# Both Fourier transforms of a fused sequence layer as unsplit fp32 products

**Profiler page.** How to read it: one execution, slowest core, us unless ns; L and a number is a source line. 1 busy time by engine, 2 the same in 40 slices (tenths; PEclk the granted TensorE clock), 3 DMA queues, 4 the chain that set the end, 5 groups by cost and what they waited for, 6 DMA issues and landing times. The chain is left out here.

```text
span 194.6 us, 3928 instructions
## 1 busy us (share of the span) xinstructions
PE 183.1 (94%) x1314; PEld 169.8 (87%) x1314; DVE 166.0 (85%) x360; ACT 132.9 (68%) x297; POOL 65.9 (34%) x88
## 2 busy tenths in 40 slices
PE   7999799996999999999999999999999999999980
PEld 7878268775999999999999999999999989999980
DVE  0379999999999999899989998999989999886263
ACT  3578485565736895798857894889478865954950
POOL 1005057181300383045601491048304540342531
PEclk9999999999999999999999999999999999999996
DMA  5991614000300000130004000300012001001003
GB/s 195 310 338 36 219 54 135 2 2 0 110 1 0 3 0 0 59 108 2 5 0 162 0 3 2 111 0 0 2 44 67 0 3 56 0 3 54 0 2 108
DMA packets 7269, 10.68 MB, mean 55 GB/s; under 512 B 721, under 2 KB 5202, under 8 KB 6994
## 3 DMA queue, kind: packets, MB, share of 16 engines
q1 hardware_dynamic: 7250, 10.44, 16.1%
HBM read 8.34 MB, written 2.10 MB: 54 GB/s over the span
## 5 line engine op out<-in xcount | busy, mean ns | idle before, releaser
L1024 POOL TENSOR_TENSOR h_lo<-h_f,h_hi 128x512 fp32r<-128x512 f32 x16 | 24.7, 1544 | 75.4 <-ACT h_hi L624 75.4
L481 PE MATMUL bank<-w_hi,h_hi 128*128 128x256 f32 x128 | 32.9, 285 | 0.0
L482 PE MATMUL bank<-w_lo,h_hi 128*128 128x256 f32 x128 | 32.4, 281 | 0.0
L741 DVE SCALAR_TENSOR_TENSOR acc<-pad,cols,acc 128x256 f32<-128x256 f32 x64 | 29.2, 528 | 0.5 <-ACT acc L561 0.5
L481 PEld LDWEIGHTS bank<-w_hi,h_hi 128*128 128x128 f32 x128 | 24.1, 188 | 0.1
L482 PEld LDWEIGHTS bank<-w_lo,h_hi 128*128 128x128 f32 x128 | 24.2, 189 | 0.0
L489 PE MATMUL bank<-w_hi,h_lo 128*128 128x256 f32 x128 | 23.5, 287 | 0.5 <-DVE h_lo L868 0.5
L489 PEld LDWEIGHTS bank<-w_hi,h_lo 128*128 128x128 f32 x128 | 18.8, 189 | 1.3 <-DVE h_lo L868 0.8
L769 DVE TENSOR_TENSOR M<-spectrum,H 128x1024 f32<-128x1024 f32 x16 | 19.4, 1213 | 0.0
L561 ACT ACTIVATE acc<-pad,cols 128x256 f32<-128x256 f32 x32 | 17.3, 589 | 0.0
L606 ACT ACTIVATE x1T_hi<-bank 128x512 fp32r<-128x512 f32 x7 | 4.2, 597 | 18.0 <-PE bank L410 18.0
(11 more groups left out here) (151 smaller groups left out, 555.2 us busy)
## 6 DMA issues: line engine op xcount, KB each, us to landing
w_f<-w_in SPq DMA_DIRECT2D x2, 1024.0 KB, 6.3
u_fa<-uT_in SPq DMA_DIRECT2D x4, 256.0 KB, 3.2
u_fb<-uT_in SPq DMA_DIRECT2D x4, 256.0 KB, 3.6
x_fa<-u_in SPq DMA_DIRECT2D x4, 256.0 KB, 2.9
x_fb<-u_in SPq DMA_DIRECT2D x4, 256.0 KB, 3.2
out<-r2a SPq DMA_DIRECT2D x4, 256.0 KB, 2.1
wqkv_f<-wqkvT_in SPq DMA_DIRECT2D x3, 256.0 KB, 3.6
out<-r2b SPq DMA_DIRECT2D x3, 256.0 KB, 2.1
```

Of the source, the lines that this page charges most:

```text
L481: pe.matmul(FFN[t][:, 0, :], h_hi[:, f, ts], w2_hi[:, fs], start=f == 0, stop=False)
L482: last = pe.matmul(FFN[t][:, 0, :], h_hi[:, f, ts], w2_lo[:, fs], start=False, stop=False)
L741: dve.scalar_tensor_tensor(out=a, in0=pad[:, m, e, tap:tap + L], scalar=cols[:, wcol:wcol + 1], in1=a, op0=ALU.mult, op1=ALU.add).then_inc ...
L1024: pool.tensor_tensor(h_lo[:, 2 * g:2 * g + 2, :], h_f[:, POOL_PAIRS.index(g), :, :], h_hi[:, 2 * g:2 * g + 2, :], ALU.subtract).then_inc(h ...
```

**Timings so far.**

| what | value |
|---|---|
| time, median of 3 runs | 196.79 us (196.43 to 196.99) |
| profiled execution: its time, its span | 196.39 us, 194.6 us |
| TensorE matmul (PE) busy | 183.1 us, 94% |
| TensorE weight load (PEld) busy | 169.8 us, 87% |
| VectorE (DVE) busy | 166.0 us, 85% |
| ScalarE (ACT) busy | 132.9 us, 68% |
| GpSimd (POOL) busy | 65.9 us, 34% |
| granted TensorE clock | 0.992 of full speed |

**Computes.**

```python
q = u @ Wq.T + bq;  k = u @ Wk.T + bk;  v = u @ Wv.T + bv      # per sequence, then (channel, position)
q = dwconv3(q);  k = dwconv3(k)                                  # causal, 3 taps, depthwise
kv = k * v
y = irfft(rfft(kv, 512) * rfft(ssm_kernel, 512), 512)[..., :256]   # a long causal convolution
y = (y + kv * D_skip) * q
x = layernorm(x + (y.T @ Wo.T + bo))
score = x @ router_weight + router_bias                          # top-k with k = all positions kept
h = gelu(x @ w1 + b1);  p = (h @ w2 + b2) * sigmoid(score)
out = layernorm(x + p)                                          # p is added where its position was selected
```

**Change tried.**

`FULL_TRANSFORM` becomes 8, so that the transforms of all sequences are plain fp32 products; the split tables shrink to half (the inverse tables' halves go) and the code that split `kvT`'s rest on VectorE, `z` on ScalarE and VectorE, and the table is no longer called. `inverse` now has the spectrum `z` as the stationary operand and the table as the moving one, so that its result has channels in the partitions at once: the copy of `y` and its four transposes go, and `gate_y` reads the result from PSUM, in the bank that the transposes wrote to. The load of two of the three projection weights is issued on ScalarE's queue, the rest stays on SyncE's in another order. The router's gate has two buffers. The order of the steps changes in the loops of all five engines; seven idle products ahead of the first become nine.

```diff
-FULL_QKV, FULL_TRANSFORM, FULL_ATT, FULL_HID = 2, 2, 1, 1
+FULL_QKV, FULL_TRANSFORM, FULL_ATT, FULL_HID = 2, 8, 1, 1
...
-        Y = bank[2]
-        YT = ATT = X1T = bank[3]
+        Y = ATT = X1T = bank[3]
...
             def inverse(s):
-                bank_free((s - 2, r2_ready[1], 1), (s - 1, y_kept, 1))
...
+                bank_free((s - 1, *x1T_read(s - 1)), (0, g1_set, 2))
                 for n in range(2):
-                    pe.wait_ge(z_hi_done[n], s + 1 - FULL_TRANSFORM)
-                    for k, table in enumerate(tab(2 + n)):
-                        pe.matmul(Y[:, :, :], table, z_hi[:, n, :, :], start=n == 0 and k == 0, stop=False)
-                for n in range(2):
-                    pe.wait_ge(z_lo_done[n], s + 1 - FULL_TRANSFORM)
-                    last = pe.matmul(Y[:, :, :], tab(2 + n)[0], z_lo[:, n, :, :], start=False, stop=n == 1)
-                last.then_inc(y_ready, 1)
-
-            def transpose_y(s):
...
+                    pe.wait_ge(z_ready[n], s + 1)
+                    for e, b in ((0, 0), (0, 1), (1, 0), (1, 1)):
+                        last = pe.matmul(Y[:, e, b * P:(b + 1) * P], z[:, n, b, e * P:(e + 1) * P],
+                                         tables[:, (2 + n) * P:(3 + n) * P], start=n == e == b == 0,
+                                         stop=n == e == b == 1)
+                    last.then_inc(z_read[n], 1)
...
-            keep_warm(Y, 7)
+            keep_warm(Y, 9)
             for i in range(-2, 9):
...
+                at(i - 1, down_hi, 1, 2)
+                at(i, transpose_x1)
+                at(i + 2, project, 1)
+                at(i - 1, down_lo, 1, 1)
+                at(i + 2, project, 2)
+                at(i - 1, down_hi, 1, 3)
+                at(i - 1, down_lo, 1, 2)
                 at(i, ffn_up_first)
                 at(i + 1, inverse)
+                at(i - 1, down_lo, 1, 3)
                 at(i, ffn_up, 2)
+                at(i, ffn_up, 3)
+                at(i, down_hi, 0, 0)
                 if i == -2:
                     filters(0)
-                at(i + 1, transpose_y)
-                at(i - 1, down_lo, 0, 3)
-                at(i, ffn_up, 3)
+                at(i + 1, attention_out)
                 at(i + 2, transpose_kv)
                 at(i, down_hi, 1, 0)
-                at(i + 1, attention_out)
-                at(i, down_hi, 0, 0)
-                at(i, down_hi, 1, 1)
                 if i == -2:
                     filters(1)
+                at(i, down_hi, 0, 1)
                 at(i + 2, forward)
-                at(i, down_lo, 1, 0)
                 at(i, down_lo, 0, 0)
...
+            act.dma_start(wqkv_f[:, 0, :], wqkvT[:, 0, :]).then_inc(ld_wqkv[0], 16)
+            act.dma_start(wqkv_f[:, 2, :], wqkvT[:, 2, :]).then_inc(ld_wqkv[2], 16)
...
                 at(i, gelu, 0)
+                at(i, make_gate)
+                at(i, gelu, 1)
...
                 at(i + 2, evacuate, 1)
+                at(i, split_h, 0)
+                at(i, split_h, 1)
+                at(i + 1, split_y2)
+                at(i, gelu, 2)
+                at(i + 3, split_u)
+                at(i, split_h, 2)
+                at(i, gelu, 3)
...
+                at(i, split_h, 3)
...
                 at(i + 2, split_kvT)
```

More of the change, by code:

```diff
@@ L47, in program @@
         tables = sb("tables", [P, 5 * P])
-        tab_hi = sb("tab_hi", [P, 4 * P], f32r)
-        tab_lo = sb("tab_lo", [P, 4 * P], f32r)
+        tab_hi = sb("tab_hi", [P, 2 * P], f32r)
+        tab_lo = sb("tab_lo", [P, 2 * P], f32r)
         ident = tables[:, 4 * P:5 * P]
@@ L92, in program @@
         z = sb("z", [P, 2, NT + 1, D])
-        z_hi = sb("z_hi", [P, 2, NT, D], f32r)
-        z_lo = sb("z_lo", [P, 2, NT, D], f32r)
-        y = sb("y", [P, NT, D])
         y2 = sb("y2", [P, KD, L])
@@ L110, in program @@
         gate_t = sb("gate_t", [P, NT])
-        gate = sb("gate", [P, NT])
+        gate = ring("gate", [P, NT])
         r2 = ring("r2", [P, NT, D])
@@ L164, in program @@
         z_ready = [sem("z_ready_re"), sem("z_ready_im")]
-        z_hi_done, z_lo_done = [sem("z_hi_re"), sem("z_hi_im")], [sem("z_lo_re"), sem("z_lo_im")]
-        y_ready, y_kept, yT_ready, y2_ready = sem("y_ready"), sem("y_kept"), sem("yT_ready"), sem("y2_ready")
+        z_read = [sem("z_read_re"), sem("z_read_im")]
+        y2_ready = sem("y2_ready")
         y2_hi_done, y2_lo_done = sem("y2_hi_done"), sem("y2_lo_done")
@@ L221, in store @@
                 sp.dma_start(out_rows[s], r2[s % 2][:, :, :]).then_inc(stored[s % 2], 16)
-            for i in range(-3, 9):
-                if i == -2:
+            for i in range(-6, 9):
+                at(i, store)
+                if i == -3:
+                    sp.dma_start(w1_f[:, :], w1).then_inc(ld_w1, 16)
+                if i == -5:
+                    sp.dma_start(wqkv_f[:, 1, :], wqkvT[:, 1, :]).then_inc(ld_wqkv[1], 16)
+                at(i + 5, load_x)
+                if i == -5:
                     sp.dma_start(skip[:, :], drow).then_inc(ld_ssm, 16)
                     sp.dma_start(ssm[:, :, :], ssmT).then_inc(ld_ssm, 16)
-                at(i + 3, load_u)
-                if i == -2:
+                if i == -4:
+                    sp.dma_start(rw[:, :], rw_in).then_inc(ld_rw, 16)
+                if i == -5:
                     sp.dma_start(tables[:, :], tables_in).then_inc(ld_tab, 16)
-                at(i - 2, store)
-                if i == -1:
+                at(i + 6, load_u)
+                if i == -4:
                     sp.dma_start(bo[:, 0, :], bo_in).then_inc(ld_bo, 16)
-                if i == -2:
-                    sp.dma_start(w2_f[:, :], w2).then_inc(ld_w2, 16)
                     sp.dma_start(wo_f[:, :], woT).then_inc(ld_wo, 16)
-                if i == 0:
-                    sp.dma_start(w1_f[:, :], w1).then_inc(ld_w1, 16)
+                if i == -6:
+                    sp.dma_start(cols[:, :], cols_in).then_inc(ld_cols, 16)
                 if i == -2:
                     sp.dma_start(b2_rows[:, :], bass.broadcast_tensor_aps(b2, b2_rows[:, :])[0]).then_inc(ld_b2, 16)
[L240 to L248, removed]
+                if i == -5:
+                    sp.dma_start(w2_f[:, :], w2).then_inc(ld_w2, 16)
             for t in range(NT):
@@ L359, in inverse @@
             def inverse(s):
-                bank_free((s - 2, r2_ready[1], 1), (s - 1, y_kept, 1))
-                if s < FULL_TRANSFORM:
-                    for n in range(2):
-                        pe.wait_ge(z_ready[n], s + 1)
-                        last = pe.matmul(Y[:, :, :], tables[:, (2 + n) * P:(3 + n) * P], z[:, n, 0:NT, :],
-                                         start=n == 0, stop=n == 1)
-                    last.then_inc(y_ready, 1)
-                    return
-                for n in range(2):
-                    pe.wait_ge(z_hi_done[n], s + 1 - FULL_TRANSFORM)
-                    for k, table in enumerate(tab(2 + n)):
-                        pe.matmul(Y[:, :, :], table, z_hi[:, n, :, :], start=n == 0 and k == 0, stop=False)
-                for n in range(2):
-                    pe.wait_ge(z_lo_done[n], s + 1 - FULL_TRANSFORM)
-                    last = pe.matmul(Y[:, :, :], tab(2 + n)[0], z_lo[:, n, :, :], start=False, stop=n == 1)
-                last.then_inc(y_ready, 1)
-            def transpose_y(s):
[L378 to L383, removed]
+                bank_free((s - 1, *x1T_read(s - 1)), (0, g1_set, 2))
+                for n in range(2):
+                    pe.wait_ge(z_ready[n], s + 1)
[4 more added lines that the diff above has]
+                    last.then_inc(z_read[n], 1)
             def attention_out(s):
@@ L475, in down_hi @@
                     else:
-                        bank_free((s + 1, y_kept, 1), (s - 1, r2_ready[1], 1))
+                        bank_free((s - 1, r2_ready[1], 1))
                 pe.wait_ge(h_hi_done[g], s + 1)
@@ L496, in _ @@
             pe.wait_ge(zeroed, 1)
-            keep_warm(Y, 7)
+            keep_warm(Y, 9)
             for i in range(-2, 9):
[L499 to L504, removed]
                 at(i - 1, down_hi, 0, 2)
[L506 to L509, removed]
+                at(i - 1, down_lo, 1, 0)
                 at(i - 1, down_lo, 0, 1)
@@ L512, in _ @@
                 at(i - 1, down_lo, 0, 2)
+                at(i - 1, down_hi, 1, 1)
+                at(i + 2, project, 0)
+                at(i - 1, down_lo, 0, 3)
+                at(i - 1, down_hi, 1, 2)
[5 more added lines that the diff above has]
+                at(i - 1, down_lo, 1, 2)
                 at(i, ffn_up_first)
                 at(i + 1, inverse)
+                at(i - 1, down_lo, 1, 3)
                 at(i, ffn_up, 2)
+                at(i, ffn_up, 3)
+                at(i, down_hi, 0, 0)
                 if i == -2:
                     filters(0)
-                at(i + 1, transpose_y)
-                at(i - 1, down_lo, 0, 3)
-                at(i, ffn_up, 3)
```

(192 more changed lines are left out.)

**Estimate beforehand.** TensorE was taken to set the pace in the steady state, busy all 20.00 us between 100 and 120 us. Sum: 196.8 + 2.0 (TensorE's work) - 3.0 (start waits 2.3, load queue 0.7) = 195.8 us, range 192.3 to 199.3.

**Outcome.** New time over old: 1.0285, so slower.

| what | before | after |
|---|---|---|
| time, median of 4 runs each | 196.61 us (196.13 to 196.99) | 202.13 us (201.72 to 202.75) |
| ratio | | 1.0285, 95% interval 1.0244 to 1.0325 |
| span of the profiled execution | 194.6 us | 200.0 us |
| TensorE matmul busy | 183.1 us | 186.9 us |
| VectorE busy | 166.0 us | 160.5 us |

The change made the kernel 2.85% slower. VectorE and ScalarE lost 5.5 and 11.7 us of work, as the diff says they must, and the span grew by 5.4 us.

A forecast was written before the change was run, and what follows sets the result against it.

The forecast's parts named there:

- TensorE gains about 2 us of work: Transforms on TensorE: unsplit forward products add 0.31 us in each of six sequences, +1.9 us; the inverse comes out about even.
- The waits at the start (3.6 us) shrink by about 2.3 us: TensorE's start: without y's copy and transposes and VectorE's splits, about 2.3 of 3.6 us of waits come back.
- A wait costs its length: Unstated assumption about TensorE's waits: the 3.6 us at the start were counted by length, with no term for the clock.
- The second load queue gives 0.7 us: Loads at the start: 0.7 us was expected from a second queue, since the first projections wait on loads.
- The tail stays: End of the kernel: the tail behind the last product was expected to stay, with no gain or loss counted.
- The strongest way to the other side: Forward transform waits 0.5 us for ScalarE's kv copy in seven sequences, little won at start: about 200 us; slower given 0.36.

**Why the prediction was wrong.**

The forecast was 195.8 us, a little faster; 202.13 us was measured, 2.85% slower. The main cause is at the start, and it isn't the unsplit products: five instructions of GpSimd run back to back from 41.0 to 47.9 us beside VectorE's convolution, whose four steps take 4.85 us instead of 1.67; the rest (the lo part) of the gated result y comes late, TensorE waits 2.83 us for it and then works 6.2 us at 1.2 instead of 2.4 GHz. When one ScalarE split was moved ahead, so that two of those five went before, the kernel took 197.03 us, 0.9987 of the kernel before (197.34 us beside it), with the products unsplit as they are; its two executions with the clock at 1.0 throughout took 195.49 and 195.87 us. When instead the four waits at the start were filled with idle products of zeros, so that they stayed as long but the clock didn't fall, it took 198.55 us, 1.008 of the kernel before (196.82 us beside it): about 3.6 of the 5.5 us lost are the clock, the rest is the waits and TensorE's added work.

- *TensorE gains about 2 us of work, 0.25 us a sequence in the steady state.* Right as a price. With the new transforms in the old order a sequence took 21.37 us against 21.14. In the changed kernel it took 21.66: the new order adds a wait of 0.19 us in each sequence, for the same rest of y, which the forecast hadn't.
- *The waits at the start (3.6 us) shrink by about 2.3 us, since VectorE loses the splits of table, kv and z, behind which TensorE waits for kv, and the copy and transposes of y go.* This step failed, and with the wrong sign. The waits at the same stage are 0.87, 2.33, 0.69 and 2.83 us, 6.7 in all. Its reason was not in the trace of the kernel before either: there the splits of kv and z are made from the third sequence on only, and that of the table (0.81 us) stands behind the first kv. Ahead of the second kv, for which TensorE waited 1.99 us, eight convolution steps took 6.28 us beside three of GpSimd's instructions, where eight had taken 3.25 us at 20.66 us (VectorE, then GpSimd):

```profile
25.21 0.81 DVE L909 TENSOR_TENSOR tab_lo<-tables,tab_hi 128x512 fp32r<-128x512 f32 x1
...
37.86 6.28 DVE L741 SCALAR_TENSOR_TENSOR acc<-pad,cols,acc 128x256 f32<-128x256 f32 x8
```
```profile
39.45 1.60 POOL L1024 TENSOR_TENSOR h_lo<-h_f,h_hi 128x512 fp32r<-128x512 f32 x1 [4.47 <-ACT h_hi L624]
41.01 1.45 POOL L1007 TENSOR_TENSOR u_lob<-u_fb,u_hib 128x512 fp32r<-128x512 f32 x1
42.42 1.44 POOL L1015 TENSOR_TENSOR x_fa<-x_fa,bo 128x512 f32<-128x512 f32 x1
```

  So the forecast counted the work that VectorE loses and not who runs beside it. The copy of y, though a cost on the chain, had kept ScalarE's queue, and so GpSimd, out of VectorE's convolution at 20.66 us: with the copy taken away and the old order kept, GpSimd's work came 3.6 us earlier, eight convolution steps took 5.27 us instead of 3.25, and the kernel took 201.43 us. With two splits put one place later there, the steps were at 3.25 us again and the kernel at 198.03, and even so the two waits for kv were 2.18 and 2.35 us, against 0.96 and 1.99 before.
- *A wait costs its length.* This was taken for granted and is the larger miss. The 2.83 us wait was followed by 6.2 us at half the clock, 3.1 us more. The Trainium skill, "TensorE: Matmul & The Clock Gate", section "What's actually happening", states that the clock is gated by how busy TensorE has been, and lists 1.2 GHz for idle and 2.4 GHz for busy; the trace agrees, 0.50 from 48.5 to 54.5 us, behind the wait, and 1.00 from 56 to 58 us.
- *The second load queue gives 0.7 us.* The kernel as a whole had nothing of it. Nine idle products instead of seven put the first projection at 4.98 instead of 4.12 us; the projections of the first sequence then took 6.2 instead of 6.8 us, and were through 0.3 us later than before. What the queue gives by itself no run shows.
- *The tail stays.* Nearly: from the end of TensorE's last product on it is 4.9 us instead of 5.5. The last sequence and the tail together gave back 1.85 us, which hides part of the loss; the reason stays open.
- *The strongest way to the other side* named a wait of the forward transform for ScalarE's copy of kv in every sequence. That wait shows only once, 0.69 us at the start. Its 200 us came near by luck, for another reason than the one it gave.

**What to carry to other kernels.**

Taking work from an engine that isn't the bottleneck also moves the start of everything behind it in its queue; look at what that meets, above all whether GpSimd then runs beside VectorE instructions with both inputs in SBUF that someone is waiting for. On TensorE, price a wait of two or three microseconds with the clock that it may cost. Filling every such wait with idle products tells the two apart; with the longest alone filled the clock fell at another (200.96 us, against 198.55 with all filled). When a kernel with a new operation and a new order is slower, run the operation in the old order too, and read its period in the steady state, since its total can be spoiled by a third thing, as it was here: 201.43 us, with a period only 0.23 us longer than before.

**What the runs showed of the hardware that was not expected.**

- A convolution step of 256 elements takes 0.4 us alone and up to 1.2 us beside GpSimd's subtractions (four in 1.67 and in 4.85 us), while a product with one input in PSUM kept its 0.69 us. GpSimd's 128x512 instructions lengthen too, from 1.28 to about 1.45 us.
- A wait of TensorE of some length does not always cost the clock. In the changed kernel's profiled execution the waits of 2.33 and 0.69 us at 25.7 to 29.4 us left it at 1.00. In two kernels with the same two waits, in which the later wait alone was shortened or filled, it fell behind them, to 0.54 over 3.3 us and to 0.50 over 6.3 us. With the new transforms in the old order a wait of 2.18 us was followed by 0.56 over 3.9 us, one of 4.20 us by 0.50 over 5.5 us, and two of 2.35 us by no fall.
- The kernel before lost nothing to its wait of 1.99 us in its profiled execution. But of its 29 executions beside the later kernels, the 17 with a mean clock of 0.984 to 0.990 took 197.5 us on average and the 12 with 0.991 to 0.997 took 196.3, so the clock seems to fall in it too; where was not seen.
